# Two-layer cross-attention kernel: one vector product moved ahead of the bias, the first steps' queries ahead of their sums, and layer 0's normalisation and statistics moved

**Trace summary.** The page is one execution under the profiler, slowest core; times in us unless marked ns, Lnnn a source line. Parts: engine busy times, 40 slices in busy tenths (PEclk is TensorE's granted clock), DMA queues, the critical chain, the costliest instruction groups (busy, mean ns, idle before and its releaser), DMA issues.

```text
span 1291.5 us, 19423 instructions
## 1 busy us (share of the span) xinstructions
PE 1172.0 (91%) x6724; PEld 987.5 (76%) x6724; DVE 931.7 (72%) x1829; ACT 650.1 (50%) x1194; POOL 327.2 (25%) x284
## 2 busy tenths in 40 slices
PE   6699999778889996889779999999999999999987
PEld 6588888666578885667668888888888888888866
DVE  4677775688678886994557777777777777777775
ACT  5477775356411111533346565655656566565641
POOL 2656564676100000000302121121211212121122
PEclk9799999999889998999879999999999999999999
DMA  6000000443000002000301222212212121221202
GB/s 212 1 1 0 0 0 1 133 133 105 35 17 1 0 0 88 1 1 0 111 30 54 58 75 51 82 51 64 69 54 79 51 79 54 61 72 51 66 26 74
DMA packets 42928, 65.76 MB, mean 51 GB/s; under 512 B 14032, under 2 KB 16976, under 8 KB 42848
## 3 DMA queue, kind: packets, MB, share of 16 engines
q1 hardware_dynamic: 40256, 56.27, 14.1%
q0 software_dynamic: 2592, 8.46, 2.3%
HBM read 58.48 MB, written 6.09 MB: 50 GB/s over the span
## 4 chain that ended last, share of the span: by engine, by line
PE 26%; ACT 12%; DVE 9%; issue 4%; DMA 1%; SPq 0%; DVEq 0%
PE ps L33 8%; PE ps L31 8%; PE ps L32 8%; DVE T L2087 3%; DVE Pl L2246 3%; ACT Ph L2054 3%; ACT SW L1983 3%; ACT E L2047 3%; ACT E L2052 3%; PE ps L1860 2%; PE ps L1861 1%; DMA over_sums<-den_row 1%; PE ps L39 0%; DMA stage<-in_Wqkv 0%; DVE E L2234 0%
## 5 line engine op out<-in xcount | busy, mean ns | idle before, releaser
L1983 ACT ACTIVATE SW<-ps 64x512 f32<-64x512 f32 x128 | 75.9, 593 | 89.1 <-DVE T L2087 87.5
L2234 DVE TENSOR_TENSOR E<-E,bias 128x512 f32<-128x512 f32 x64 | 44.3, 693 | 79.0 <-ACT E L2047 79.0
L561 POOL TENSOR_TENSOR PTl<-PT,PTh 128x512 fp32r<-128x512 f32 x64 | 82.5, 1290 | 60.1 <-ACT PTh L489 60.1
L2246 DVE TENSOR_TENSOR Pl<-E,Ph 128x512 fp32r<-128x512 f32 x64 | 44.5, 695 | 65.0 <-ACT Ph L2054 64.8
L2047 ACT ACTIVATE E<-ps 128x512 f32<-128x512 f32 x64 | 38.2, 597 | 99.6 <-PE ps L33 99.5
L31 PE MATMUL ps<-XTh,Wi0h 128*128 128x256 f32 x256 | 73.6, 288 | 0.0
L32 PE MATMUL ps<-XTl,Wi0h 128*128 128x256 f32 x256 | 73.5, 287 | 0.0
L33 PE MATMUL ps<-XTh,Wi0l 128*128 128x256 f32 x256 | 73.5, 287 | 0.0
L33 PE MATMUL ps<-XTh,Wi1l 128*128 128x256 f32 x256 | 72.4, 283 | 0.0
L32 PE MATMUL ps<-XTl,Wi1h 128*128 128x256 f32 x256 | 72.4, 283 | 0.0
L31 PE MATMUL ps<-XTh,Wi1h 128*128 128x256 f32 x256 | 72.3, 283 | 0.0
(11 more groups left out here) (355 smaller groups left out, 4099.0 us busy)
## 6 DMA issues: line engine op xcount, KB each, us to landing
over_sums<-den_row SPq DMA_DIRECT2D x64, 256.0 KB, 3.6
stage<-in_Wqkv SPq DMA_DIRECT2D x30, 384.0 KB, 4.1
stage<-in_Wo SPq DMA_DIRECT2D x28, 256.0 KB, 4.0
ctx_in<-in_ctx SPq DMA_DIRECT2D x8, 256.0 KB, 5.5
X<-in_x SPq DMA_DIRECT2D x1, 2048.0 KB, 11.1
w_down_quantized<-H SPq DMA_DIRECT2D x8, 256.0 KB, 2.0
wdT<-w_down_quantized SPq DMA_DIRECT2D x2, 1024.0 KB, 6.2
out_x<-X SPq DMA_DIRECT2D x8, 256.0 KB, 2.0
```

The source lines that it names most:

```text
L561: pool.tensor_tensor(by_group(PTs[1], g), by_head(PT[:, g % 2]), by_group(PTs[0], g).bitcast(F32), ALU.subtract).then_inc(pt_lo, 1)
L1983: act.activation(SW[to * HF:(to + 1) * HF], psQ(half)[(1 - to) * HF:(2 - to) * HF], ACT.Copy)\
L2234: dve.tensor_tensor(E[:].rearrange("p (j q) -> p j q", j=J1), E[:].rearrange("p (j q) -> p j q", j=J1), bias[:].unsqueeze(1).broadcast_to( ...
L2246: dve.tensor_tensor(Pl[:], E[:], Ph[:].bitcast(F32), ALU.subtract).then_inc(S["p_lo"], 1)
```

**Starting point.**

- Median of 3 runs: 1295.98 us (1294.53 to 1296.66)
- The profiled execution's own time: 1293.31 us
- Its span: 1291.5 us
- TensorE, matmuls: 1172.0 us busy, 91% of the span
- VectorE: 931.7 us, 72%
- ScalarE: 650.1 us, 50%
- GpSimd: 327.2 us, 25%
- TensorE in the 200 us from 900 us on: 195.49 us busy, granted clock 1.00
- TensorE in the 20 us from 640 us on (layer 1 begins): 13.38 us busy, granted clock 0.77

**Computes.**

```python
x = x + _L0_xattn_ref(_layernorm(x), ctx, ctx, L0_Wq, L0_Wk, L0_Wv, L0_Wo)
x = x + _L0_ffn_ref(_layernorm(x), w_gate, w_up, w_down, ri_in, ri_mid)
x = x + _L1_xattn_ref(_layernorm(x), ctx, ctx, mask, L1_Wq, L1_Wk, L1_Wv, L1_Wo)
x = x + _L1_ffn_ref(_layernorm(x), weight_packed, weight_scale, weight_var_mask, bias)

# _L1_xattn_ref
q = apply_rope((query @ Wq).reshape(b, t, h, d))     # x * cos + rotate_half(x) * sin
k = apply_rope((key @ Wk).reshape(b, t, kv_h, d))
v = (value @ Wv).reshape(b, t, kv_h, d)
logits = einsum('btkgd,bTkd->bkgtT', q.reshape(b, t, kv_h, g, d), k) * ATTN_MULT
logits = where(mask, 30.0 * tanh(logits / 30.0), -1e30)
attn = einsum('bkgtT,bTkd->btkgd', softmax(logits), v)
return attn.reshape(b, t, h * d) @ Wo
```

**Change tried.** In layer 1, `q_first` stands ahead of the addition of the bias in VectorE's order. In the first two steps TensorE turns one of the last two rows of x in each and projects the queries three ahead before `weigh`, not after it; the eighth row goes through bank 7. At the end one high and one low part of the last product's input are taken earlier. In layer 0's attention the next row of x is normalised before group 0 rather than in group 1, the statistics of the rows leave this stage for the start of the next, and the reciprocal deviation is computed at that stage's end. Left out below are declarations and arguments that are only passed on.

```diff
@@ -624,10 +624,10 @@
             def body(dve, b, u, before, here, more):
                 for g in range(G0):
+                    if g == 0 and more:
+                        normalize(b + 1)
                     if here:
                         shift(b, g)
-                    if g == 1 and more:
-                        normalize(b + 1)
                     if g == 2 and more:
                         x_lo(b + 1)
                     if g == 0 and before:
@@ -643,18 +643,12 @@
                         dve.wait_ge(y_psum, b)
                         dve.tensor_tensor(X[:, b - 1], psB, X[:, b - 1], ALU.add).then_inc(x_added, 1)
-                        dve.wait_ge(x_added, b)
-                        dve.bn_stats(stats[:, b - 1], X[:, b - 1]).then_inc(stat_done, 1)
-
             normalize(0)
             x_lo(0)
             dve.memset(Vb[0][:].bitcast(F32), 0.0).then_inc(vb_zero, 1)
             q_lo(0)
             dve.memset(Vb[1][:].bitcast(F32), 0.0).then_inc(vb_zero, 1)
             rows(body)(dve)
-            for b in range(B):
-                dve.wait_ge(stat_done, b + 1)
-                dve.bn_aggr(mv[:, b], stats[:, b]).then_inc(stat_done, 1)
 def bcast(ap, n):
@@ -827,8 +821,6 @@
             def _(pool):
                 pool.iota(pid[:], [[P, KC]], base=0, channel_multiplier=1).then_inc(S["pid_ready"], 1)
-                pool.wait_ge(S["eps_added"], 1)
-                pool.tensor_tensor(rstd[:], rstd[:], minus_half[:], ALU.pow).then_inc(S["rstd_ready"], 1)
                 pool.wait_ge(S["idx_loaded"], 32)
                 def gather_rows(n):
@@ -875,6 +867,8 @@
                         gather_down(s - 1)
                     if 3 <= s < len(units) + 3:
                         scale(s - 3)
+                pool.wait_ge(S["eps_added"], 1)
+                pool.tensor_tensor(rstd[:], rstd[:], minus_half[:], ALU.pow).then_inc(S["rstd_ready"], 1)
             @block.tensor
             def _(pe):
@@ -978,8 +972,21 @@
             @block.vector
             def _(dve):
-                dve.tensor_scalar(rstd[:], mv[:, :, 1:2], EPS, None, ALU.add).then_inc(S["eps_added"], 1)
                 dve.tensor_scalar(minus[:], ident[:], -1.0, None, ALU.mult).then_inc(S["minus_ready"], 1)
+
+                def statistics(b):
+                    dve.bn_stats(stats[:, b], X[:, b]).then_inc(S["stat_done"], 1)
+
+                def moments():
+
+                    dve.wait_ge(S["stat_done"], B)
+                    for b in range(B):
+                        dve.bn_aggr(mv[:, b], stats[:, b]).then_inc(S["aggregated"], 1)
+                    dve.wait_ge(S["aggregated"], B)
+                    dve.tensor_scalar(rstd[:], mv[:, :, 1:2], EPS, None, ALU.add).then_inc(S["eps_added"], 1)
+
+                for b in range(6):
+                    statistics(b)
                 dve.wait_ge(S["ri_loaded"], 16)
                 dve.wait_ge(S["pid_ready"], 1)
                 dve.tensor_copy(rif, ri[:]).then_inc(S["as_float"], 1)
@@ -988,6 +995,8 @@
                 for k in range(KC):
                     dve.tensor_scalar(pick[:, k], rif, pidf[:, k:k + 1], None, ALU.is_equal).then_inc(S["pick_ready"], 1)
+                statistics(6)
+                statistics(7)
                 def split_lo(n):
                     rows, i = rows_of(n), ups_before(n)
@@ -1017,6 +1026,8 @@
                 for s in range(len(units) + 1):
                     if s < len(units) and is_up(s):
                         split_lo(s)
+                    if s == 1:
+                        moments()
                     if s >= 1:
                         scale_down(s - 1)
@@ -1724,7 +1735,7 @@
         m8, live = sb("m8", [P, P], mybir.dt.uint8), sb("live", [P, 1])
         m, q_bias, live_rope = A[:, 0], A[:, 1], A[:, 2:4]
-        psX = lambda b: ps[:, 5 + b % 2, :]
+        psX = lambda b: ps[:, 5 + b % 2 if b < 6 else 7, :]
         psM = ps[:, 4, 0:P]
         psR = ps[:, 3, 0:2 * P].rearrange("p (n q) -> p n q", n=2)
@@ -1877,11 +1888,10 @@
                         output(s - 2)
                     if follows(s, 1):
                         turn_k(s + 1)
-                    if first_step(s):
-                        turn_x(6)
-                        turn_x(7)
-                        pe.wait_ge(S["xt_lo"], B)
-                    weigh(s, u)
+                    if s < 2:
+                        turn_x(6 + s)
+                    else:
+                        weigh(s, u)
                     if follows(s, HALVES):
                         ahead = b + HALVES
                         n3, pair, half = n if ahead < B else 1 - n, ahead % B // 2, ahead % 2
@@ -1890,6 +1900,9 @@
                             pe.wait_ge(S["w_lo"], (g + 1) * SLICES + KC)
                         pe.wait_ge(S["q_two"], s + 2)
+                        if s < B - HALVES:
+
+                            pe.wait_ge(S["xt_lo"], 2 * pair + 2)
                         project_q(n3, pair, half, 0)
                         project_q(n3, pair, half, 1).then_inc(S["q_psum"], 1)
                     elif s == STEPS - 3:
@@ -1924,7 +1939,7 @@
                 def turn_x(b):
                     pe.wait_ge(S["xh_ready"], b + 1)
                     if b >= 2:
-                        pe.wait_ge(S["xt_lo"], b - 1)
+                        pe.wait_ge(S["xt_lo"], b if b == 7 else b - 1)
                     for k in range(KC):
                         last = pe.transpose(psX(b)[:, k * P:(k + 1) * P], xh[b % 2][:, k * P:(k + 1) * P], ident[:])
                     last.then_inc(S["xt_psum"], 1)
@@ -2060,10 +2075,9 @@
                         split_hi(act, group, group % 2, w)
                     if follows(s, 1):
                         k_high(s + 1)
-                    if first_step(s):
-                        x_high(6)
-                        x_high(7)
                     sums_out(s)
+                    if s < 2:
+                        x_high(6 + s)
                     if follows(s, 2):
                         q_high(s + 2, ahead // 2 % 2, ahead % 2)
                     if s:
@@ -2072,8 +2086,9 @@
                         ffn_high(s - (STEPS - 3))
                 steps(act, body)
+                ffn_high(3)
                 turned_high(STEPS - 1)
-                for r in range(3, B):
+                for r in range(4, B):
                     ffn_high(r)
             @block.vector
@@ -2230,11 +2245,11 @@
                         over(s - 1)
                     if last_group and b >= 3:
                         ffn_moments(b - 3)
+                    if follows(s, 2):
+                        q_first(s + 2, ahead % 2)
                     dve.wait_ge(S["tanh_ready"], s + 1)
                     dve.tensor_tensor(E[:].rearrange("p (j q) -> p j q", j=J1), E[:].rearrange("p (j q) -> p j q", j=J1),
                                       bias[:].unsqueeze(1).broadcast_to([P, J1, P]), ALU.add).then_inc(S["masked"], 1)
-                    if follows(s, 2):
-                        q_first(s + 2, ahead % 2)
                     if follows(s, 1):
                         rope_keys(s + 1)
                     if s == STEPS - 3:
@@ -2244,9 +2259,6 @@
                         ffn_normalize(s - STEPS + 4)
                     dve.wait_ge(S["p_hi"], s + 1)
                     dve.tensor_tensor(Pl[:], E[:], Ph[:].bitcast(F32), ALU.subtract).then_inc(S["p_lo"], 1)
-                    if first_step(s):
-                        x_low(6)
-                        x_low(7)
                     if follows(s, 2):
                         q_second(s + 2)
                     if follows(s, 1):
@@ -2257,6 +2269,8 @@
                         k_low(s + 1)
                     if s >= 2:
                         add(s - 2)
+                    else:
+                        x_low(6 + s)
                     if s:
                         normalize(s - 1)
                     if follows(s, 2):
@@ -2277,9 +2291,9 @@
                 add(STEPS - 2)
                 ffn_stats(6)
                 ffn_moments(6)
+                ffn_low(3)
                 normalize(STEPS - 1)
                 turned_low(STEPS - 1)
-                ffn_low(3)
                 ffn_add(2)
                 ffn_normalize(5)
                 ffn_low(4)
```

More of the change, by code:

```diff
@@ L295, in layer0_attention @@
     ot_psum, ot_hi, ot_lo = sem("a_ot_psum"), sem("a_ot_hi"), sem("a_ot_lo")
-    y_psum, x_added, stat_done = sem("a_y_psum"), sem("a_x_added"), sem("a_stat_done")
+    y_psum, x_added = sem("a_y_psum"), sem("a_x_added")
     psA = ps[:, 0, :]
@@ L758, in need, with ffn0_prepare_weights @@
         eng.wait_ge(sem, value)
-def ffn0_prepare_weights(nc, t, sem, ps, ident, mv, rstd, minus_half, w_down, work, pick, W, minus, packed, maxima):
+def ffn0_prepare_weights(nc, t, sem, ps, ident, X, stats, mv, rstd, minus_half, w_down, work, pick, W, minus, packed, maxima):
     with ExitStack() as here:
@@ L780, in ffn0_prepare_weights @@
```

(4 more changed lines are left out.)

**Predicted.** TensorE was taken to bound layer 1's attention, with one bubble in every step. From 1296 us, 21 (bubble), 3 (layer 1's start) and 5 (layer 0) were taken off: 1267 us, range 1258 to 1280.

**Outcome.** Change in run time: -2.4%.

| | Before | After |
|---|---|---|
| Median | 1295.26 us | 1262.86 us |
| Ratio, 95% interval | | 0.9758 [0.9745, 0.9771] |
| Span of the profiled execution | 1291.5 us | 1259.8 us |

The account below looks back on a forecast made before the run.

Parts of the forecast that it names:

- The bubble in every step: Layer 1's attention steps: TensorE's sums wait for Pl, some 0.37 us lost per step; removing it gains about 61 x 0.35, 21 us.
- The chain from tanh to `Pl`: Layer 1's steps: with the cosine product first and the copy beside the bias, the chain shortens by about 0.6 us.
- No other wait takes over in the step: Layer 1's steps: nothing else that TensorE needs waits in the step, so the bubble's gain stays.
- The way to a slower kernel: Layer 1's steps: reciprocal's DMA holds VectorE's queue, delaying the bias 0.4 us in 64 steps, about 1320 us; slower 0.02.
- The opening of layer 1: Queries fill the 2.3 us XTl wait and first two steps' stalls; part returns in step 2; gain 3 us, some clock.
- Layer 0: Transposes of x wait 8.0 us for xh in 7 rows; normalising before group 0 ends that; gain 5 us.
- The statistics moved to the next stage: Layer 0's statistics go into a stage that begins by waiting for its indices: nil to 1 us gained.
- The tail: End of layer 1: the prediction's sum has no term for the parts of the last product's input taken earlier.

**Why the time fell, and where the prediction was right and wrong.**

The main cause lies in layer 1's attention. In ScalarE's order of work the copy of the swapped halves for a later step's queries stood between tanh and the exponential, and it waited for VectorE's cosine product, which ran only after the bias. So the exponential, which needed nothing but the bias, began 1.14 us after the bias had ended, where it now begins 0.04 us after it, and TensorE lost 0.37 us in each step before the sums of the exponentials. Moving the product alone made the kernel 23.8 us faster, of 31 in all; moving the copy behind the exponential on ScalarE, with VectorE's order untouched, made it 23.6 us faster. The 56 middle steps of the 64 take 510.1 us with either, as after the whole change, and 531.3 us before.

Step by step:

- **The bubble in every step, forecast at 21 us.** Right in mechanism and close in size. TensorE's loss was sized from one matmul's start to the next, 0.37 us a step, and not by the idle mark of 0.22 us. The 56 steps gave 21.2 us, 0.38 us each (21.2 / 56). By idle time alone it would have been about 12 us (12.05 us idle in those steps before). Run alone, the moved product gave 23.8 us (21.7 to 25.9).
- **The chain from tanh to `Pl`, forecast to get about 0.6 us shorter.** This was sized too small: with the bias starting just behind tanh on both sides, `Pl` starts 2.06 us after the bias in place of 3.14, 1.1 us sooner, as the cosine product (0.69 us) left the chain and the copy (0.60) came beside the bias. It changed nothing in the sum, since either figure is more than the 0.37 us that TensorE lost.
- **No other wait takes over in the step.** Right: with the product moved alone TensorE has no wait between 700 and 1170 us, and after the whole change `Pl` is ready 0.65 us before the transpose ahead of the sums.
- **The way to a slower kernel: the reciprocal's transfer holds VectorE's queue and delays the bias, 1320 us.** It did not come about: in the step read after the change the bias waited for tanh alone, and started 0.03 us after tanh had ended.
- **The opening of layer 1, forecast at 3 us with part given back in step 2.** The size is borne out by a difference only: the edits of layer 1's opening and tail together gave 7.4 us, those of the tail alone 4.5, which leaves about 2.9, with room for anything between 0 and 6. And what came back did so through another wait than was said. It was said that the bias would be held up by the reciprocal of the late sums. What the trace of the kernel after shows is VectorE waiting for ScalarE's copy of the turned x, which stands behind the late copy of the sums, and with it the low part of the queries, for which the scores of step 2 wait 2.40 us. The bias of that step then waits for tanh only:

```profile
662.48 0.59 ACT L2018 ACTIVATE sums<-ps 8x512 f32<-8x512 f32 x1 [1.84 <-PE ps L1872]
...
662.97 0.57 ACT L2032 ACTIVATE XTh<-ps 128x512 fp32r<-128x512 f32 x1
...
663.58 0.69 DVE L2180 TENSOR_TENSOR XTl<-ps,XTh 128x512 fp32r<-128x512 f32 x1 [2.42 <-ACT XTh L2032]
...
664.78 0.68 DVE L2118 TENSOR_TENSOR QT1l<-T,QT1h 128x512 fp32r<-128x512 f32 x1
...
665.52 0.73 PE L31 MATMUL ps<-QT1h,KT1h 128*128 128x512 f32 x1 [2.40 <-DVE QT1l L2118]
...
667.77 0.69 DVE L2251 TENSOR_TENSOR E<-E,bias 128x512 f32<-128x512 f32 x1 [0.85 <-ACT E L2062]
```

  In step 1 the bias did start late, 0.85 us after tanh had ended, but behind three instructions of VectorE's that the same copy had held up, of which the reciprocal is the shortest (0.19 us).

  How the gain of the opening divides stays open. In the stretch of the opening, 4.3 us shorter after the change (64.7 to 60.4), TensorE's waits fell by 1.2 us only (16.5 to 15.3), and its granted clock was 0.84 before and 0.89 after, so a part of it may well be clock, as was forecast. But kernels without the opening's edit took 64.7, 64.5 and 64.6 us there and also 61.0, 61.0 and 61.8, at granted clocks from 0.78 to 0.86, and the one with 61.8 had no edit in layer 1 at all.
- **Layer 0, forecast at 5 us.** This step failed in size. Its mechanism was right: the wait for the normalised x is gone from all rows but the first, and the seven later rows are 3.5 us shorter (139.0 to 135.5). But the 8.0 us that were read as the wait to be removed hold 3.7 us for the normalisation of the first row itself, which the change does not touch, so that 4.3 us were there to be had. And layer 0's edits alone gave 1.2 us, and 0 is within the interval (-2.6 to +0.3). About 1 us went into a stretched copy of GpSimd's in the first row, but a run that undid just that was no faster as a whole (0.6 us below before). Where the rest of the rows' gain went is open. The statistics moved to the next stage, taken as nil to 1 us gained, gave nothing that shows: in the two kernels with edits in layer 0 only that stage took 109.5 and 110.0 us, before 109.3.
- **The tail, forecast at nothing.** The step failed by leaving a term out: the sum passed over the high and the low part of the last product's input that are taken earlier there. Run alone, these two moved instructions gave 4.5 us (2.8 to 6.2). VectorE had stood in a wait for a transfer, with ready work queued behind it that TensorE was waiting for, 2.59 us.

The sum missed by 4 us: 1267 forecast, 1262.86 measured; as a gain, 29 us were forecast and 31 measured. That the sum came so close is in part luck. The two wrong terms, 5 for about 1 and 0 for about 4.5, nearly cancel; the rest is that the cosine product gave 2.8 us more than was counted, and 0.7 us of the starting point (1296 against 1295.26). Layer 1's opening and tail together, layer 0 alone and the moved product alone add up to 32.4 us (23.8 + 7.4 + 1.2), and the whole change gave 31, within their intervals.

**What to carry to other kernels.**

When an engine's operation starts late, look at what stands before it in that engine's own queue, and what that item waits for: here, an item with no bearing on this step held a critical one, and either of two orders cured it. Size a gap of TensorE from one start to the next, less what the matmul ahead costs in a row of others, and not by its idle mark, as the tail of the matmul ahead is counted busy: 0.37 us a step against 0.22. Before summing a row of waits, take out those that the edit cannot reach: 3.7 of 8.0 us here. And before a wait on a transfer, put all work that is ready and that another engine wants: two moved instructions in a tail that runs once gave 4.5 us.

**What the runs showed of the hardware.**

**A gap of 2.7 us can cost more than itself.** In the last steps of the kernels in which the last product's fourth input was not taken earlier, TensorE idles 2.6 to 2.75 us. In four of their five traces the granted clock fell behind that gap: matmuls of one kind went from 0.39 or 0.40 to 0.63 us. With layer 0's edits alone:

```profile
1270.30 0.47 PE L31 MATMUL ps<-Wi0h,XTh 128*128 128x512 f32 x1 [2.68 <-DVE XTl L2230]
1270.61 0.40 PE L32 MATMUL ps<-Wi0l,XTh 128*128 128x512 f32 x1
...
1271.23 0.63 PE L31 MATMUL ps<-Wi0h,XTh 128*128 128x512 f32 x1
```

Windows of 10 us in that kernel, from just before the first of these matmuls, and around the same place with that input taken earlier and nothing else changed, show TensorE's granted clock at 0.83, part of the window at its lower level of 1.2 GHz, and at 1.00, all of it at 2.4 GHz:

```profile
1269.70:1279.70 10.00, 9.40 (x36) 7.57 (x37) 5.71 (x11) 0.70 (x2) 1.34 (x2) 0.83 0.14 52
```

```profile
1265.00:1275.00 10.00, 10.00 (x49) 8.20 (x48) 7.79 (x14) 2.18 (x4) 3.13 (x4) 1.00 0.36 131
```

The stretch of the last steps and the tail took 81.0 to 82.1 us in those four, 80.3 us in the trace of before, where the clock held, and 76.8 to 77.5 us in the three kernels with the input taken earlier, where it held in each. So the edit removes the gap (80.3 to 77.5, 2.8 us) and, in these traces, the drop behind it (82.1 in two kernels whose last steps are those of before, 1.8 us more); where both come, they are 4.6 us, in agreement with the 4.5 us of the edit run alone. One trace of each kernel is too few to say how often the clock falls.

**A stretched copy on GpSimd.** In the first row of layer 0, with the normalisation right behind a fill by VectorE, in the kernel after:

```profile
43.74 4.66 POOL L555 TENSOR_TENSOR QS<-QS,zero 128x512 fp32r<-128x512 f32 x2 [7.86 <-DVE QS L602]
44.05 2.19 DVE L650 MEMSET Vbl<- 128x2560 f32 x1 [0.48 <-issue]
46.15 0.36 DVE L593 TENSOR_SCALAR xh<-X,mv,rstd 128x512 f32<-128x512 f32 x1
47.55 1.09 PE L362 MATMUL ps<-ident,QS 128*128 128x128 f32 x4 [5.35 <-POOL QS L555]
```

The two copies take 4.66 us, and 2.03 us once the normalisation is moved away, with the fill still there. It is the first of them that is stretched, from 1.04 to 3.67 us: the transposes that wait for it start at 47.55, 0.14 us after 43.74 + 3.67. The Trainium skill's SBUF — State Buffer, section Who interferes with whom, says that a VectorE `tensor_scalar` in a two-port mode and a GpSimd operation exclude one another, and that the one that issues first keeps the port. That the two interfere the traces bear out. Order and length they do not: the stretched copy had started 2.4 us before the normalisation's recorded start, and it got 2.6 us longer, where that normalisation is recorded with 0.36 us, and with no less than 0.54 in the kernels without the stretch. Which of the records is rough, and whether this instruction ran in a two-port mode, was not tried.
